# Relation messages scattered to rows of their own, in order of source bins, and summed from there by one-hot products

**Profile.** How to read it: one execution, slowest core, us unless ns; L and a number is a source line. 1 busy time by engine, 2 the same in 40 slices (tenths; PEclk the granted TensorE clock), 3 DMA queues, 4 the chain that set the end, 5 groups by cost and what they waited for, 6 DMA issues and landing times. The chain is left out here.

```text
span 9336.3 us, 147074 instructions
## 1 busy us (share of the span) xinstructions
PE 7214.2 (77%) x34582; PEld 5572.7 (60%) x34582; DVE 4882.9 (52%) x12591; ACT 1935.9 (21%) x5149; POOL 6918.4 (74%) x6291
## 2 busy tenths in 40 slices
PE   2666666665777777779888898888884699998997
PEld 2555555553444444447777777777773477776776
DVE  6555454546777777762222222222225567667666
ACT  1111111111222222222222222222222112222221
POOL 3777777776777777758888888888882677777774
PEclk6555555555555555557777777777775555555555
DMA  7222222222333333334444444444448333333332
GB/s 260 77 69 69 67 69 69 69 69 73 89 88 88 89 90 90 89 85 56 56 56 55 56 55 56 55 56 55 56 56 217 96 92 91 91 92 91 91 90 65
DMA packets 809418, 765.70 MB, mean 82 GB/s; under 512 B 128472, under 2 KB 701362, under 8 KB 809073
## 3 DMA queue, kind: packets, MB, share of 16 engines
q0 software_dynamic: 375872, 414.65, 26.1%
q1 hardware_dynamic: 340391, 271.94, 9.6%
q10 hardware_dynamic: 92938, 77.03, 2.7%
HBM read 544.72 MB, written 224.78 MB: 82 GB/s over the span
## 5 line engine op out<-in xcount | busy, mean ns | idle before, releaser
L1412 POOL DMA_INDIRECT scat<-msg_out,msg_idx x1564 | 2414.3, 1544 | 492.2 <-issue 346.6
L2002 POOL DMA_INDIRECT soft_rows<-proj,soft_slot x1564 | 1503.8, 962 | 679.6 <-issue 443.4
L721 POOL DMA_INDIRECT L_rows<-H,L_slot x1568 | 1487.6, 949 | 606.3 <-issue 591.7
L988 POOL DMA_INDIRECT L_rows<-H,L_slot x1568 | 1503.8, 959 | 480.8 <-issue 395.5
L1478 DVE SCALAR_TENSOR_TENSOR msg_lhs<-msg_dst_sp,msg_node,msg_ps_c 128x512 f32<-128x512 f32 x784 | 551.0, 744 | 2032.4 <-ACT msg_dst_sp L1433 2030.7
L1505 PEld LDWEIGHTS msg_ps_msg<-msg_hb,msg_lhs 128*128 128x128 f32 x6272 | 1493.0, 328 | 183.7 <-issue 182.9
L1505 PE MATMUL msg_ps_msg<-msg_hb,msg_lhs 128*128 128x128 f32 x6272 | 1600.5, 436 | 0.5 <-DVE msg_lhs L1478 0.5
L861 PE MATMUL L_sum<-L_onehot,L_rows 128*128 128x64 f32 x3136 | 698.8, 397 | 687.2 <-DMA L_rows<-H,L_slot 657.5
L861 PEld LDWEIGHTS L_sum<-L_onehot,L_rows 128*128 128x128 f32 x3136 | 641.4, 303 | 772.5 <-issue 329.7
L1199 PE MATMUL L_sum<-L_onehot,L_rows 128*128 128x64 f32 x3136 | 762.2, 425 | 439.2 <-DMA L_rows<-H,L_slot 389.9
L1199 PEld LDWEIGHTS L_sum<-L_onehot,L_rows 128*128 128x128 f32 x3136 | 698.3, 328 | 632.3 <-issue 424.6
(11 more groups left out here) (365 smaller groups left out, 10446.2 us busy)
## 6 DMA issues: line engine op xcount, KB each, us to landing
L_rows<-H,L_slot POOLq DMA_INDIRECT x3136, 2.5
msg_hb<-HB SPq DMA_DIRECT2D x392, 128.0 KB
soft_at_in<-in_edge_attr_dram SPq DMA_DIRECT2D x195, 256.0 KB
scat<-L_zeros SPq DMA_DIRECT2D x64, 408.0 KB
rel_parts<-scat SPq DMA_DIRECT2D x100, 256.0 KB, 5.1
HB<-L_prod ACTq DMA_DIRECT2D x49, 512.0 KB, 2.9
scat<-msg_out,msg_idx POOLq DMA_INDIRECT x1564, 3.3
soft_rows<-proj,soft_slot POOLq DMA_INDIRECT x1564
```

The source lines that it names most:

```text
L721: pool.indirect_dma_start(rows[:, k, j, :], None, t["H0"], bass.IndirectOffsetOnAxis(ap=slot[:, k, j:j + 1], axis=0)).then_inc(gathered[k] ...
L988: pool.indirect_dma_start(rows[:, k, j, :], None, t["H1"], bass.IndirectOffsetOnAxis(ap=slot[:, k, j:j + 1], axis=0)).then_inc(gathered[k] ...
L1412: pool.indirect_dma_start(t["scat"][j], bass.IndirectOffsetOnAxis(ap=idx[:, k, j:j + 1], axis=0), out[:, k, j, :], None, compute_op=ALU.ad ...
L2002: pool.indirect_dma_start(rows[:, s % SC, j, :], None, t["proj"], bass.IndirectOffsetOnAxis(ap=slot[:, s, j:j + 1], axis=0)).then_inc(gath ...
```

**Timings so far.**

- time, median of 3 executions: 9321.86 us (9320.15 to 9323.26)
- the profiled execution: its time: 9338.03 us
- the profiled execution: its span: 9336.3 us
- mean granted TensorE clock: 0.593 of full speed
- busy: TensorE matmuls, GpSimd, VectorE, ScalarE: 77%, 74%, 52%, 21%
- accumulating scatters of the relation phase, x1564: 2414.3 us busy, 492.2 us idle before them
- gathers of the GCN phase, x1568: 1503.8 us busy, 480.8 us idle before them

**Task.**

```python
def _L2_gnn_ref(x, bases, comps, alpha, edge_index, edge_type):
    row, col = (edge_index[0], edge_index[1])      # src, dst
    deg = jax.ops.segment_sum(ones, row, num_segments=n)
    deg_inv = jnp.where(deg > 0, jax.lax.rsqrt(jnp.maximum(deg, 1.0)), 0.0)
    norm = deg_inv[row] * deg_inv[col]
    h_j = x[col]
    c_e = comps[edge_type]                         # 50 relations, 4 bases
    hj_b = c_e[:, :, None] * h_j[:, None, :]
    msg = jnp.einsum('ebd,bdf->ef', hj_b, bases)
    msg = msg * alpha[edge_type] * norm[:, None]
    return jax.ops.segment_sum(msg, row, num_segments=n)
...
h = relu(layernorm(x)); x = x + L0_gru(h)          # sums by dst
h = relu(layernorm(x)); x = x + L1_gcn(h)          # sums by dst
h = relu(layernorm(x)); x = x + L2_relation(h)     # sums by src: the change
h = relu(layernorm(x)); x = x + L3_attention(h)    # sums by dst
```

**Patch.** Setup of the places: the GRU phase also counts, for the first 25/49 of the groups and for the rest, how many edges have their source in each bin of 128 nodes, and writes zeros to a table of 252,416 rows of 132 floats (133 MB). The GCN phase gives every edge a row of its own in that table: edges of a chunk are ordered by bin, each bin begins at a multiple of 256 rows, and an edge's place is the bin's first row plus the number of edges of the bin before it, which running products in one PSUM bank count (`rank_within` before the read, `rank_past` after it).

The relation phase loses the same-source matrix, its product and the copies; a message goes, with its source's number in the bin, to its own row by a plain scatter, four groups in flight. The rows come back in blocks of 512 (each two units of 256 rows of one bin), a one-hot matrix of the source's number multiplies them, and VectorE adds each unit's 128 columns to the sums, which stay in SBUF. The first chunk's 252 blocks go beside the second chunk's scatters, six blocks to four groups; the second chunk's 240 blocks come after the last scatter. The projection phase reads the sums in SBUF.

The core of the diff:

```diff
-COPIES = 4
+WR = F + 4
+UNIT = 2 * P
+BLOCK = 2 * UNIT
+BQ = 6
...
+        self.CUT = self.NGP // GB * 25 // 49
+        first = min(self.CUT * GB * GE, n_edges)
+        most = [edges // UNIT + self.NT for edges in (first, n_edges - first)]
+        self.SETS = [-(-units // (2 * BQ)) for units in most]
+        self.BASE = [0, self.SETS[0] * BQ * BLOCK]
+        self.FIRST_UNIT = [0, self.SETS[0] * BQ * 2]
+        self.ROWS = sum(self.SETS) * BQ * BLOCK
+        self.TABLE = self.ROWS + J * P
...
-            n = 0
...
+            def clear(i, r, w, s):
+                sp.wait_ge(multiplied, r * GB + s + 1)
+                if w is not None:
+                    sp.wait_ge(cleared, (r * GB + s + len(rest)) * 16)
+                sp.nop(nofuse=True)
+                sp.dma_start(table[:, ds((i * GB + s) * (PER * WR), PER * WR)], zeros[:, 0:PER * WR]).then_inc(cleared, 16)
...
+                for j in range(J):
+                    mm = pe.matmul(ps_hist[0:HI, HI + chunk[0]:HI + chunk[0] + 1], hi_hot[:, k, j, :], one_b[:, :],
+                                   start=False, stop=False, skip_group_check=True)
...
-            def find_repeats(i, r, w, s):
+            def find_bins(i, r, w, s):
                 n, g = r * GB + s, i * GB + s
-                link = Link(v, dv, n * 3 + 3)
-                v.wait_ge(ids_in[s // IB], r * 32 + 32)
+                v.wait_ge(ids_in[s // IB], r * 16 + 16)
                 v.wait_ge(coeffed, n + 1)
+                bin_hot(v, t, bins[:, s % U, :, :], g, w, ps_columns[:, 0:HI])
                 v.tensor_scalar(type_hot[:, s % 2, :], types[:, s // IB, s % IB, :], t["pcol"][0:T50, 0:1], None, ALU.is_equal).then_inc(hot, 1)
-                v.wait_ge(spread, n + IB + 2)
...
+
+            def find_ranks(i, r, w, s):
+                n, g = r * GB + s, i * GB + s
+                v.wait_ge(within, n + 1)
+                if w is None:
+                    Link(v, dv, n)(v.tensor_tensor(ranks[:, :, :], seen, bins[:, s % U, :, :], ALU.mult))
+                    v.tensor_reduce(place[:, ds(g * J, J)], ranks[:, :, :], AX_X, ALU.add).then_inc(ranked, 1)
+                else:
+                    link = Link(v, dv, n * 2)
+                    link(v.tensor_tensor(ranks[:, :, :], seen, bins[:, s % U, :, :], ALU.mult))
+                    link(v.tensor_reduce(rank[:, s % 2, :], ranks[:, :, :], AX_X, ALU.add))
+                    v.tensor_tensor(place[:, ds(g * J, J)], place[:, ds(g * J, J)], rank[:, s % 2, :], ALU.add).then_inc(ranked, 1)
...
+            def begin_chunk(k, groups):
+                if groups:
+                    pe.wait_ge(ranked, groups)
+                pe.matmul(seen, firsts[0:HI, k, :], bcast(lower[0:HI, 0:HI], 1, J), start=True, stop=False, skip_group_check=True)
+
+            def rank_within(i, r, w, s):
+                n, k = r * GB + s, s % U
+                pe.wait_ge(hot, n + IB + 2)
+                mm = pe.matmul(seen, before[:, :], bins[:, k, :, :], start=False, stop=False, skip_group_check=True)
+                for j in range(J - 1):
+                    mm = pe.matmul(seen[:, j + 1:J, :], every[:, :], bcast(bins[:, k, j, :], 1, J - 1 - j),
+                                   start=False, stop=False, skip_group_check=True)
+                mm.then_inc(within, 1)
+
+            def rank_past(i, r, w, s):
+                n, k = r * GB + s, s % U
+                pe.wait_ge(ranked, n + 1)
+                pe.matmul(seen, past[:, :], bins[:, k, :, :], start=False, stop=False, skip_group_check=True)
+                for j in range(1, J):
+                    pe.matmul(seen[:, 0:j, :], every[:, :], bcast(bins[:, k, j, :], 1, j),
+                              start=False, stop=False, skip_group_check=True)
...
-            with_nodes(pe, S, t, [(1, spread_ids), (0, find_coefficients), (0, multiply)],
-                       [(0, turn), (2, mix), (10, turn_normed), (12, base_first), (14, base_second)])
+            with_nodes(pe, S, t, [(0, rank_within), (0, find_coefficients), (0, multiply), (0, rank_past)],
+                       [(0, turn), (2, mix), (10, turn_normed), (12, base_first), (14, base_second)], at_cut=begin_chunk)
...
-                for q in range(COPIES):
-                    sp.dma_start(parts[:, k, q, :].rearrange("p (n f) -> p n f", n=Q), tiles_of(t["scat"][q], i * Q, Q)).then_inc(loaded[k], 16)
...
-                link(v.tensor_tensor(parts[:, k, 0:HALF, :], parts[:, k, 0:HALF, :], parts[:, k, HALF:COPIES, :], ALU.add))
-                link(v.tensor_tensor(total[:, :, :].rearrange("p n f -> p (n f)"), parts[:, k, 0, :], parts[:, k, 1, :], ALU.add))
...
+def with_blocks(eng, S, t, stages, blocks, after=None):
+
+    turns = S.NGP // U
+    first = S.CUT * GB // U + 2
+    assert first + S.SETS[0] < turns
+    wide = eng.value_load(t["wide"][0:1, 0:1], min_val=0, max_val=1)
+
...
+        if at is not None:
+            for q in range(BQ * s // U, BQ * (s + 1) // U):
+                block_step(at, q, skip=skip)
+
+    def block_step(at, q, done=False, skip=False):
+        for behind, block in blocks:
+            if (not done or behind > 0) and not (skip and q < behind):
+                block(at + (q - behind) // BQ, (q - behind) % BQ)
...
+    def rows_of(lo, hi):
+        for q in range(BQ):
+            block_step(lo, q, skip=True)
+        with eng.Fori(lo + 1, hi) as i:
+            for q in range(BQ):
+                block_step(i, q)
+        finish(hi)
...
+    with eng.Else():
+        for s in range(-max(ahead for ahead, _ in stages), 0):
+            step(0, s)
+        with eng.Fori(0, first) as i:
+            for s in range(U):
+                step(i, s)
+        if after is not None:
+            after(S.CUT * GB // U, 1)
+        if blocks:
+            for s in range(U):
+                step(first, s, 0, True)
+            with eng.Fori(first + 1, first + S.SETS[0]) as i:
+                for s in range(U):
+                    step(i, s, i - first)
+            finish(S.SETS[0])
+        else:
+            with eng.Fori(first, first + S.SETS[0]) as i:
+                for s in range(U):
+                    step(i, s)
+        for i in range(first + S.SETS[0], turns):
+            for s in range(U):
+                step(i, s)
+        if after is not None:
+            after(turns, 2)
+        if blocks:
+            rows_of(S.SETS[0], S.SETS[0] + S.SETS[1])
+
...
+            def return_rows(i, q):
+                b = i * BQ + q
+                sp.wait_ge(totalled, b + 1)
+                sp.nop(nofuse=True)
+                sp.dma_start(back[:, q % R3, :, :], tiles_of(t["sorted"], b * 4, 4)).then_inc(returned[q % R3], 16)
+            with_blocks(sp, S, t, [(0, load)], [(0, return_rows)], after=chunk_landed)
...
-                for j in range(J):
-                    pool.wait_ge(landed[j], k * 16 + 16)
+                    pool.dma_start(out[:, k, j, :], t["HB"][0:P, 0:WR]).then_inc(landed[k], 16)
 
             def scatter(i, r, w, s):
-                k = s % R2
                 if w is None and isinstance(i, int) and i * U + s >= real:
                     return
-                pool.wait_ge(out_copied, r * U + s + 1 + R2)
-                pool.nop(nofuse=True)
+                if w is not None:
+                    pool.wait_ge(landed[s - 1], r * (16 * J) + (16 * J) * (1 + (s > 0)))
+                    pool.nop(nofuse=True)
                 for j in range(J):
-                    pool.wait_ge(landed[j], (r * U + s) * 16 + 32)
+                    pool.wait_ge(out_copied, r * U + s + 1 + R4)
                     pool.nop(nofuse=True)
-                    pool.indirect_dma_start(t["scat"][j], bass.IndirectOffsetOnAxis(ap=idx[:, k, j:j + 1], axis=0),
...
+                    pool.indirect_dma_start(t["sorted"], bass.IndirectOffsetOnAxis(ap=idx[:, s, j:j + 1], axis=0),
+                                            out[:, s, j, :], None, **({} if w is None else {"compute_op": ALU.add})).then_inc(landed[s], 16)
+            with_blocks(pool, S, t, [(0, scatter)], [])
...
-            def copy_msg(i, r, w, s):
-                n = r * U + s
+                act.activation(dst_sp[:, s % R2, :, :], by_tile(ps_dst[:, :]), ACT.Copy).then_inc(dst_copied, 1)
+
+            def copy_out(i, r, w, s):
+                n, g = r * U + s, i * U + s
+                act.wait_ge(landed[s], r * (16 * J) + 16 * J)
+                act.activation(idx[:, s, :], t["place"][:, ds(g * J, J)], ACT.Copy)
+                act.activation(out[:, s, :, F:F + 1], t["lo"][:, ds(g * J, J)].rearrange("p (j a) -> p j a", a=1), ACT.Copy)
                 act.wait_ge(mixed, n + 1 + R4)
-                act.wait_ge(summed, n + 1 + R4 - R2)
...
+                act.activation(out[:, s, :, 0:F], ps_msg[s % R2][:, :].rearrange("p (j f) -> p j f", j=J), ACT.Copy).then_inc(out_copied, 1)
+            with_blocks(act, S, t, [(1, copy_dst), (0, copy_out)], [])
...
-            def find_same(i, r, w, s):
...
```

(85 more changed lines are left out.)

293 lines of the change are left out of this document (148 added, 145 removed).

**Estimate beforehand.** GpSimd's scatters set the relation phase's pace, with TensorE nearly binding after the change, and DMA bound the projection phase. 9322 - 290 - 80 + 100 = 9052, stated as 9,060 us, 8 in 10 between 8,870 and 9,310.

**After the run.** Run time went down by 3.4%.

The changed kernel takes 9009.05 us (median of 4 runs, 8996.33 to 9011.46) against 9322.42 us for the kernel before: a ratio of 0.9662, 95% interval 0.965 to 0.9674, 313 us less.

What follows compares the result with a forecast made beforehand.

Steps and rivals of the forecast that it cites:

- the price of a scatter on GpSimd: Relation phase: plain scatter expected to cost like a 952 ns gather, not 1544 ns, so 5.0 us a group.
- 2906 us for the old stage: Relation phase before the change: four accumulating scatters, 7.4 us a group, over 391 groups at GpSimd's pace.
- TensorE had to make room: Relation phase: with plain scatters TensorE nearly binds; same-source product (1.5 us a group) goes, mix perhaps 3.1 instead of 4.1.
- The stage with scatters and blocks: Relation phase, 42 mixed turns of four groups and six blocks: 23 us each with TensorE's clock rising, 970 us.
- The late blocks: 240 second-half blocks after the last scatter, unhidden: 2.1 us each, 500 us; 3.2 us each in the slower case.
- The GCN phase: Ranking products make TensorE 5.4 us a group against GpSimd's 5.0 unless the clock rises: 80 us more.
- The projection phase: Bound by DMA at share 1.02; losing four of five loads, 26 MB, saves 70 to 90 us.
- relation phase: Scatters alone, mixed turns and late blocks together: about 2620 us, 290 less.
- GCN and GRU: Added cost in front: 80 us in GCN, 20 us in the first phase for counting and clearing 133 MB.
- the groups with scatters alone: Relation phase: 224 groups scattered without blocks take 5.1 us each, 1140 us.

**Why the prediction was right in its sum, and which steps missed.**

The prediction was 9,060 us, 262 less than before; 9009 us was measured, 313 less. The main cause of the measured outcome is the price of a scatter on GpSimd. An accumulating one takes 1542 ns, a plain one 958, with 0.30 us between two in both; over 1564 of them the stage from first to last scatter went from 2890 to 1974 us. With accumulation alone put back into the changed kernel, into rows of zeros, that stage took 2888 us and the kernel 9917 us, 908 us more. The prediction had read this price from the gathers of the phase before, 952 ns, and it carried over. Its 2906 us for the old stage is 16 too many: 7.4 us for each of 391 groups are 2893, and 2890 were measured.

**TensorE had to make room: right.** The prediction said that TensorE would nearly bind once GpSimd was faster. Taking accumulation out of the old kernel alone gave only 9099 us: TensorE was then busy 100% of the stage and held it at 6.8 us a group. The change takes away the same-source product, 1.5 us a group, and makes the weights of the mix contiguous. With these weights alone put back to the strided form the changed kernel took 9193 us, 184 more: a strided weight load takes 330 ns at either level of TensorE's clock, a contiguous one 192 at the higher level and 333 at the lower. The loss is where returned blocks run beside the scatters at a high clock (24.4 us for four groups and six blocks instead of 20.2); with scatters alone the strided form still kept 5.1 us a group. That the rest of the room, 6.8 to 5.1 us, is the product's and its copy's is argued from these two kernels; no run puts the product back by itself.

**The stage with scatters and blocks: mis-sized.** A block is 512 rows that come back to be summed. The prediction said 23 us for a turn of four groups and six blocks, 970 us in all, on the ground that TensorE would be short of time. Measured were 20.2 us (595 scatters in 750 us, 1.26 us each): GpSimd kept the pace. The granted clock rose to 0.93 from 0.76 in the stretch without blocks, and TensorE was busy only 87% of the time. That term was 42 x 2.8 = 118 us too dear.

**The late blocks: mis-sized, and its path was incomplete.** It said 2.1 us for each of the 240 blocks after the last scatter, 500 us, from TensorE's 1.5 us of products and a wait for the data. They took 2.50 us each, 600 us, and so gave back two thirds of the 916. It looked at TensorE and the DMA and left out VectorE: one-hot 0.69 us, addition 0.29 us, 0.65 us of gap, addition 0.29 us. TensorE's weight loads waited 0.9 us a block for these additions, and VectorE 0.24 us for landings. With six buffers for returned rows instead of three the waits for landings were gone, the kernel took 8925 us and a block 2.20 us. With VectorE's two register loads of a block (0.3 us each) moved ahead of the one-hot it took 9049 us; the gap between the additions went, and a longer one came up before the one-hot. How much of the rest is the loads and how much TensorE's clock, which moved with each of these kernels (0.67 in the changed kernel, 0.80 with six buffers, 0.52 with the loads moved), stays open.

**The GCN phase: the price did not come.** It added 80 us there and 20 us in the GRU phase, for ranking products at the rate of clock 0.50, which made 5.4 us of TensorE against GpSimd's 5.0 a group "unless the clock rises". It did: 0.50 before and 0.72 after over 2250 to 4100 us. TensorE was busy 76% of the stretch (74% before) though it had 6880 matmul records instead of 4228, and GpSimd issued 1479 gathers in it instead of 1473. The relation phase's first scatter started at 4168 us instead of 4181, of which most is spread between executions: the old kernel with plain scatters, unchanged up to there, had it at 4172. The 133 MB of zeros nearly doubled the traffic of the GRU phase (130 GB/s against 70 over 230 to 2250 us) at no visible price.

**The projection phase: the step that failed.** It said that this phase was bound by DMA because the DMA engines' share was 1.02, and that dropping four of five loads would save 80 us. It saved 11 us. The timeline of the kernel after, one turn of four node tiles:

```profile
6806.11 1.65 ACT L1402 ACTIVATE rel_h_q<-rel_res,rel_mean,rel_var 128x128 f32<-128x128 f32 x4 [2.93 <-DVE rel_mean L1373]
...
6807.81 1.11 PE L1417 MATMUL rel_ps_h<-ident,rel_h_q 128*128 128x128 f32 x4 [3.08 <-ACT rel_h_q L1402]
...
6808.97 0.60 ACT L1404 ACTIVATE rel_hT<-rel_ps_h 128x512 f32<-128x512 f32 x1 [1.21 <-PE rel_ps_h L1417]
...
6809.61 2.13 PE L1423 MATMUL rel_ps_b<-node_wT,rel_hT 128*128 128x132 f32 x8 [0.69 <-ACT rel_hT L1404]
...
6811.85 0.77 DVE L1367 TENSOR_TENSOR rel_prod<-rel_ps_b,proj_b 128x264 f32<-128x264 f32 x2 [3.05 <-PE rel_ps_b L1423]
...
6813.13 1.65 ACT L1402 ACTIVATE rel_h_q<-rel_res,rel_mean,rel_var 128x128 f32<-128x128 f32 x4 [2.85 <-DVE rel_mean L1373]
```

and of the kernel before, the same instruction in two turns:

```profile
7153.58 1.65 ACT L1321 ACTIVATE rel_h_q<-rel_res,rel_mean,rel_var 128x128 f32<-128x128 f32 x4 [2.17 <-DVE rel_mean L1292]
...
7160.60 1.65 ACT L1321 ACTIVATE rel_h_q<-rel_res,rel_mean,rel_var 128x128 f32<-128x128 f32 x4 [2.17 <-DVE rel_mean L1292]
```

The round is ScalarE, TensorE, ScalarE, TensorE, VectorE, and back to ScalarE: 6813.13 - 6806.11 = 7.02 us after, 7160.60 - 7153.58 = 7.02 us before. The DMA share went from 1.01 to 0.46 over 165 us of the phase in each, the next to last figure of these lines, before and after, and the turn stayed as long as it was:

```profile
7085.00:7250.00 165.00, 74.07 (x275) 58.12 (x276) 133.72 (x498) 56.55 (x139) 0.00 (x0) 0.50 1.01 297
```

```profile
6750.00:6915.00 165.00, 75.67 (x280) 59.01 (x280) 88.89 (x452) 58.38 (x143) 0.00 (x0) 0.50 0.46 145
```

The instructions of the chain each waited for the one before; in the old kernel the list of waits over 7100 to 7240 us holds none that ended in a landing. A look at who waits for whom would have shown this.

**The sum.** The terms of the prediction make 270 us less; the spans of the profiled executions differ by 342. The misses in us, measured less forecast, are: relation phase -26 (in it -118 for the stage with blocks and +100 for the late blocks, which nearly cancel; the rest is the groups with scatters alone and rounding), projection +69, GCN and GRU -112, attention, left out of the forecast, -3. They add up to -72. The median of 9009 us is 51 below the 9,060 and inside the range of 8,870 to 9,310. That it came so close is luck in part: four terms were off by 69 to 118 us each, two of either sign.

**What to carry to other kernels.**

Where GpSimd issues the DMAs, price its instruction by kind from the trace, plain against accumulating, and then ask which engine is next: taking 38% off the scatter's price gave 227 us of the stage by itself and 916 with TensorE relieved. A DMA share near 1 says that much is moved, not that anybody waits for it; look for waits that end in a landing before counting on bytes saved. Work that cannot start before the last of its input is exposed in full: here 240 blocks of 2.5 us took back 600 of 916 us.

**What was not expected of the hardware.**

- The time of an indirect DMA on GpSimd hangs on accumulation, not on direction: gather 947 ns, plain scatter 958 ns, accumulating scatter 1542 ns (both scatters alike for rows of 512 and of 528 bytes).
- A weight load of 128x128 f32 with a stride of four elements has a median of 330 ns, at a granted clock of 0.50 as at 1.00; the contiguous one has 333 ns at 0.50 and 192 at 1.00. A higher clock does not help the strided one: 16 matmul records of the mix, one group, took 4.0 to 4.1 us in the strided kernel; in the kernel after they took 2.05 us at the higher level and 3.78 at the lower.
- More products did not lengthen a phase on TensorE: with 2.0 us more of ranking products a group (687 us of matmul time in them over the 341 groups from 2300 to 4000 us) the mean granted clock was 0.72 instead of 0.50, and the phase kept its length. That the products raised the clock is not shown by a run of its own; other products and vector passes of the phase changed at the same time.
